# Flamingo block with six local-attention layers on eight cores: a new order of all passes, and four edits beside it

## The chip, the cores and the metric

The kernel runs on all 8 cores of one Trainium2 chip. There is no traffic between the cores: each works on one half of one sequence and reads its own copy of the weights. The metric is the device time in microseconds of the slowest core.

## The reference, cut to what matters

```python
x = x + tanh(g_xattn) * cross_attention(layernorm(x), context)     # 16 heads of 8, 256 tokens
h = layernorm(x)
for i in range(6):                                                  # DEPTH
    s = shift_tokens(h)                     # half of the columns come from the token before
    q, k, v = s @ Wqkv[i]                   # 128 -> 3 * 1024, 16 heads of 64
    q, k = rotary(l2norm(q) * qs), rotary(l2norm(k) * ks)
    a = softmax(8 * q @ k.T) @ v            # windows of 32 tokens: the own window and the one before
    h = a @ Wo[i] + h
    s = shift_tokens(h)
    n = (s - mean) / sqrt(var + 1e-5) * ln_g + ln_b
    up, gate = n @ W1[i] + b1               # 128 -> 2 * 341
    h = (up * gelu(gate)) @ W2[i] + b2 + h
x = x + tanh(g_ffn) * h
```

Everything is float32. There are 4 sequences of 256 tokens. A sequence is split over two cores; the second of each pair recomputes some windows so that no data need be exchanged.

## The kernel before, in words

A core holds the state transposed, features on the partitions and 256 tokens in the columns (`xs` ahead of attention, `xs1` ahead of the FFN). The 256 tokens are 8 windows ("slots") of 32. The cross-attention part comes first, written out by hand. Then each layer is done in two or three groups of windows (FIRST, MIDDLE, LAST). A pair (layer, group) is called a pass: (0,0), (0,1), (0,2), (1,1), (1,2) and so on up to (5,2), 13 passes. Two passes are under way at any time and alternate between two sets of PSUM banks; the next layer's projection of a group waits for that group's new state (`x_ready`).

A pass is a list of stages. On TensorE: `fill` (L662, the projections: one item for the queries and keys of a window, and one item for the values of two windows), `turn_qk` (L696, four transposes a window), `scores` (L710), `values` (L736, 128 matmuls of 32 rows in a pass of three windows), `out_project` (L772), `centre` and `variance` (L783, L798), `gate` and `up` (L814), `down` (L824). On ScalarE: `take`, `square`, `copy_qkT`, `exponents`, `copy_attT`, `deviation`, `load_gelu`, `feed`, `gelus`, `load_exp`. On VectorE: `square_sums`, `sines`, `unit`, `shift`, `sums`, `weigh`, `turn_probs` (one 32x32 block transpose over all of a pass's probabilities, L1245), `add_x1`, `normalise`, `inner`, `new_x`. On GpSimd: the rotary `tables`, `cosines`, `rotate`.

The order of the work on each engine is a plan written out as numbers. `STARTS` has a start time for each pass, and `WHEN` has for each stage and each kind of pass its offset from that start. Each engine issues its stages sorted by start plus offset (`ORDER`, L190, and `run`, L195); the numbers set the order alone, and what really holds an instruction back are its semaphore waits. The kinds (`KIND`, L78) let the passes from (3,1) to (4,2) share one row of offsets.

SyncE's queue issues all loads in one order (L431 to L475): the inputs (`in_a`, `in_w` with all weights of the cross attention, `in_b`, the mask, `in_c`), layer 0's weights and `Wqkv` of layer 1; then for each further layer `Wo`, the FFN's weights and, last, `Wqkv` of the layer after it. Each load waits for the last reader of the buffer that it overwrites: `load_qkv(layer)` for all projections of layer - 2, `load_out` for the out-projections of layer - 1, `load_ffn` for gate, up and down of layer - 1.

The FFN's input is made in three steps. `normalise` (VectorE, L1269) multiplies the centred values by the reciprocal deviation. `feed` (ScalarE, L1007) scales by `ln_g` and adds `ln_b`. Then `load_gelu` (L993) loads the table for `gelus`, behind `feed` in ScalarE's queue.

The cross attention ends in two halves of 128 tokens. `add_cross`, `norm_cross` and `start_x` (VectorE, L1175 to L1178) run for half 0 and then half 1 ahead of all stages of the passes; so do both `cross_deviation` (ScalarE, L923). TensorE turns the second half in front of the third projection item (L676).

Of the kernel before, what the change touches and what calls it, by code (L numbers as in the profile page):

```python
# [4 lines left out]
ALU = mybir.AluOpType  # L5
# [7 lines left out]
P = 128  # L13
# [31 lines left out]
WARM_UPS = 10  # L45
# [31 lines left out]

KIND = {at: n if n < 7 else max(6, n - 3) for n, at in enumerate(SEQUENCE)}  # L78
# [3 lines left out]
BEFORE = {at: max((a for a in SEQUENCE if a < at and SET[a] == SET[at]), default=None) for at in SEQUENCE}  # L82

# [16 lines left out]


def parts(name, at):

    if name == "fill":
        return len(fill_items(at))
    if name == "take_values":
        return len(value_items(at))
    if name in BY_SLOT:
        return len(FILLED[at])
    if name in BY_GROUP:  # L110
        return 1
    if name == "tables":
        return 2 if at[1] == MIDDLE and at[0] + 1 < DEPTH else 0
    return NCH if name in CHUNKED else 2 if name in BY_BANK else 1
# [3 lines left out]
STARTS = {(0, 0): 0, (0, 1): 2.51, (0, 2): 6.42, (1, 1): 32.516, (1, 2): 62.695, (2, 1): 81.653, (2, 2): 101.087,  # L118
          (3, 1): 118.56, (3, 2): 136.073, (4, 1): 153.587, (4, 2): 171.1, (5, 1): 188.613, (5, 2): 203.717}
WHEN = {  # L120
    "fill": [[0, 0.9, 11.88], [0, 0.9, 2.97, 10.27, 11.17], [0, 8.71, 9.61, 15.812, 18.09],
# [3 lines left out]
    "take_values": [[12.9], [11.665, 12.254], [21.71, 25.506], [16.544, 24.414, 30.073], [8.47, 18.487],  # L125
                    [10.226, 18.174], [6.525, 12.155], [6.535, 12.165], [13.984, 14.573], [6.469, 7.058]],
    "take": [[1.02, 1.92], [1.17, 1.92, 3.99], [1.74, 9.849, 10.63], [1.02, 4.04, 11.087, 11.987, 14.045],
             [1.02, 2.3, 4.635], [1.02, 1.92, 3.967, 6.466], [1.02, 1.92, 4.026], [1.02, 1.92, 4.036],
             [1.02, 1.92, 5.965], [1.02, 2.3, 4.74]],
    "square": [[2.48, 3.08], [2.48, 3.08, 5.05], [2.42, 11.75, 13.092], [6.28, 9.837, 12.547, 13.147, 14.725],  # L130
               [1.7, 2.98, 5.315], [2.48, 3.08, 4.647, 7.146], [2.48, 3.08, 4.706], [2.48, 3.08, 4.716],
               [2.48, 3.08, 6.645], [1.7, 4.14, 5.42]],
    "sines": [[1.7, 2.6], [2.16, 3.1, 8.18], [3.33, 11.062, 11.752], [2.15, 4.72, 12.215, 13.864, 17.684],
              [2.805, 5.41, 7.85], [2.137, 3.786, 6.546, 7.236], [2.196, 3.845, 6.975], [2.206, 3.855, 6.985],
              [3.285, 4.665, 6.645], [1.7, 3.11, 5.55]],
    "cosines": [[2.354, 3.614], [4.884, 6.144, 9.924], [11.008, 12.268, 13.528], [1.7, 4.72, 11.767, 13.027, 14.725],
                [1.7, 2.98, 5.5], [1.7, 4.34, 5.6, 8.12], [1.7, 4.34, 5.6], [1.7, 4.34, 5.6], [1.7, 2.96, 6.74],
                [1.7, 2.98, 6.76]],
    "rotate": [[4.874, 6.134], [7.404, 8.664, 11.304], [19.04, 20.3, 21.56], [3.08, 6.1, 15.985, 17.245, 18.505],
               [4.24, 6.76, 8.66], [3.08, 6.86, 9.38, 10.64], [3.08, 6.86, 8.12], [3.08, 6.86, 8.12],  # L140
               [4.22, 5.48, 8.12], [4.24, 5.5, 8.14]],
# [1257 lines left out]
```

## Time and profile before

| | us |
|---|---|
| median of 3 runs (lowest, highest) | 324.51 (322.33, 326.93) |
| the profiled execution | 324.22 |
| its span on the slowest core, core 7 | 322.4 |
| spans of the other cores | 309.0 to 320.4 |

The profile is that of core 7. Busy is the time in which an engine executes; an idle stretch in front of an instruction is put down to what released it, or to "issue" where the engine waited for nothing that the profile shows. The granted clock is TensorE's clock as a share of 2.4 GHz.

### The profile page before, as it was taken

Reading aid. Unit: us, or ns where it says so; the run is one execution under the profiler, and the core shown is the slowest. Engines: PE = TensorE matmul, PEld = TensorE weight load, DVE = VectorE, ACT = ScalarE, POOL = GpSimd, SP = SyncE. Lnnn points to the kernel's source line nnn. Section 1 sums busy time; section 2 is a strip of 40 time slices with the busy share of each in tenths; the row PEclk is TensorE's granted clock in tenths of the full one; section 3 lists DMA queues with packets and bytes.
Section 4 is the critical chain, followed back from the end, with each engine's and each line's share of the span. In section 5 each row is a group of like instructions: output and inputs, shape, how many; then the busy total and the mean of one; then the engine's idle time right before and its main releaser. Section 6 shows DMA issues by size and latency. Waiting matters only on the chain.

```text
span 322.4 us, 10431 instructions; the slowest of 8 cores (309.0 to 322.4 us)
## 1 busy us (share of the span) xinstructions
PE 249.8 (77%) x4469; PEld 162.5 (50%) x4469; DVE 202.0 (63%) x414; ACT 186.1 (58%) x363; POOL 131.8 (41%) x110
## 2 busy tenths in 40 slices
PE   6568766988976975977979788677886697886795
PEld 2445422466653652752737456256463483644583
DVE  2798159865469459258587675915859239568613
ACT  3435538544395484385775758618676266694275
POOL 3203519892066207507419190660725304553000
PEclk9955779795599799599999889959999677997998
DMA  6994000000000207000252003600028000220000
GB/s 169 327 285 149 0 1 3 2 3 4 0 2 2 68 21 247 2 2 2 69 154 115 0 4 92 235 8 2 2 69 230 37 2 2 68 72 2 2 2 14
DMA packets 13949, 19.90 MB, mean 62 GB/s; under 512 B 1680, under 2 KB 10448, under 8 KB 13776
## 3 DMA queue, kind: packets, MB, share of 16 engines
q1 hardware_dynamic: 13904, 19.24, 19.6%
q8 instruction: 36, 0.59, 0.7%
q14 instruction: 9, 0.07, 0.1%
HBM read 19.14 MB, written 0.10 MB: 60 GB/s over the span
## 4 chain that ended last, share of the span: by engine, by line
PE 52%; DVE 17%; ACT 15%; issue 11%; DMA 2%; POOL 2%; SPq 0%; DVEq 0%; ACTq 0%; POOLq 0%
PE ps L690 18%; PE ps L779 9%; PE ps L758 6%; PE ps L707 6%; ACT L993 3%; DVE xmax L1099 3%; ACT qkT L968 2%; PE ps L814 2%; DMA mask_u<-mask 2%; DVE gelu L1278 2%; PE ps L623 2%; PE ps L731 2%; DVE xs L1285 2%; DVE raw L1222 2%; DVE row_max L1220 2%
## 5 line engine op out<-in xcount | busy, mean ns | idle before, releaser
L523 POOL TENSOR_TENSOR by_cos<-raw,rot_cos 128x512 f32<-128x512 f32 x41 | 51.8, 1276 | 136.1 <-ACT raw L929 136.1
L690 PE MATMUL ps<-w_qkv,xs 128*32 128x512 f32 (+1 forms) x656 | 75.2, 561 | 26.7 <-issue 14.0
L532 POOL TENSOR_TENSOR by_sin<-by_sin,by_cos 128x512 f32<-128x512 f32 x41 | 51.6, 1275 | 1.6
L690 PEld LDWEIGHTS ps<-w_qkv,xs 128*32 128x32 f32 x656 | 19.3, 119 | 56.6 <-issue 37.3
L929 ACT COPY raw<-ps 128x512 f32<-128x512 f32 x41 | 24.0, 584 | 28.4 <-PE ps L690 28.3
L1210 DVE TENSOR_TENSOR by_sin<-by_sin,ps 128x512 f32<-128x512 f32 x41 | 26.7, 683 | 21.0 <-ACT ps L958 20.2
L968 ACT COPY qkT<-ps 128x512 f32<-128x512 f32 x41 | 23.3, 587 | 24.2 <-PE ps L707 23.9
L779 PEld LDWEIGHTS ps<-by_cos,w_o 128*128 128x128 f32 x208 | 32.2, 243 | 8.0 <-issue 7.8
L779 PE MATMUL ps<-by_cos,w_o 128*128 128x96 f32 (+2 forms) x208 | 34.3, 332 | 1.0 <-issue 0.8
L1201 DVE TENSOR_TENSOR by_sin<-ps,rot_sin 128x512 f32<-128x512 f32 x41 | 27.7, 679 | 6.7 <-ACT raw L929 6.4
L758 PE MATMUL ps<-raw,v_row 32*64 32x64 f32 (+1 forms) x1664 | 22.6, 241 | 11.0 <-issue 10.5
L758 PEld LDWEIGHTS ps<-raw,v_row 32*64 32x64 f32 x1664 | 20.5, 141 | 20.9 <-issue 11.5
L707 PE MATMUL ps<-in_a,by_sin 128*128 128x128 f32 x164 | 26.9, 304 | 4.2 <-DVE by_sin L1210 2.9
L707 PEld LDWEIGHTS ps<-in_a,by_sin 128*128 128x128 f32 x164 | 20.4, 157 | 12.8 <-DVE by_sin L1210 8.5
L1184 DVE TENSOR_REDUCE ps<-squares 128x8 f32<-128x512 f32 x41 | 26.3, 682 | 0.7 <-ACT squares L949 0.6
L949 ACT ACTIVATE squares<-raw 128x512 f32<-128x512 f32 x41 | 24.7, 628 | 0.5
L814 PE MATMUL ps<-ffn_in,w 128*128 128x96 f32 (+2 forms) x156 | 20.2, 281 | 1.5 <-ACT ffn_in L1007 1.5
L1269 DVE TENSOR_TENSOR normed<-ps,rstd 128x96 f32<-128x96 f32 (+2 forms) x13 | 3.3, 257 | 27.2 <-ACT rstd L990 27.2
L814 PEld LDWEIGHTS ps<-ffn_in,w 128*128 128x128 f32 x156 | 18.2, 189 | 4.0 <-ACT ffn_in L1007 3.0
L1220 DVE TENSOR_REDUCE row_max<-ps 128x6 f32<-128x384 f32 (+2 forms) x26 | 14.3, 551 | 9.1 <-PE ps L731 9.1
L981 ACT COPY by_cos<-ps 128x768 f32<-128x768 f32 (+2 forms) x13 | 10.4, 800 | 16.4 <-PE ps L758 16.4
L502 POOL TENSOR_TENSOR rot_cos<-in_c 128x768 f32<-128x768 f32 (+2 forms) x6 | 12.3, 2044 | 16.6 <-DVE q_grp L1115 16.5
(124 smaller groups left out, 382.1 us busy)
## 6 DMA issues: line engine op xcount, KB each, us to landing
w_qkv<-Wqkv SPq DMA_DIRECT2D x18, 512.0 KB, 7.3
w_o<-Wo SPq DMA_DIRECT2D x6, 512.0 KB, 4.0
in_c<-pack_c SPq DMA_DIRECT2D x1, 2048.0 KB, 12.4
w<-W SPq DMA_DIRECT2D x6, 341.0 KB, 4.1
w<-W SPq DMA_DIRECT2D x6, 192.0 KB, 4.7
in_w<-pack_w SPq DMA_DIRECT2D x1, 640.0 KB, 6.6
in_a<-pack_a SPq DMA_DIRECT2D x1, 320.0 KB, 3.5
in_b<-pack_b SPq DMA_DIRECT2D x1, 135.0 KB, 7.0
```

What stands on the lines that cost most here:

```text
L523: nc.gpsimd.tensor_tensor(by_cos[:, slot].rearrange("p (k h d) -> p k h d", k=2, d=HDIM), raw[:, slot].rearrange("p (k h d) -> p k h d", k ...
L532: nc.gpsimd.tensor_tensor(by_sin[:, slot], by_sin[:, slot], by_cos[:, slot], ALU.add).then_inc(rot_done.sem, 1)
L690: mm = nc.tensor.matmul(ps[WIN * q:WIN * q + WIN, FILL[n % 2], width * i:width * i + width], xs[:, WIN * slot:WIN * slot + WIN], weights[: ...
L707: mm = nc.tensor.transpose(ps[:, turn_bank(at, part), P * b:P * b + P], by_sin[:, slot, P * b:P * b + P], ident)
L758: mm = nc.tensor.matmul(ps[HDIM * odd:HDIM * odd + HDIM, banks[q], col:col + n_cols], v_row[rows, slot + 1, d:d + HDIM], turned[rows, odd, ...
L779: mm = nc.tensor.matmul(ps[:, ATT[SET[at]][0], T_Y:T_Y + n], w_o[:, a, :], attT(at)[:, n * a:n * a + n], start=(a == 0), stop=(a == 2 * QU ...
L814: mm = nc.tensor.matmul(ps[0:fs, ATT[SET[at]][up], P * j:P * j + n], w_1[:, f:f + fs], ffn_in[:, SET[at], 0:n], start=True, stop=True)
L949: nc.scalar.activation(squares[:, n % SQUARES], raw[:, FILLED[at][part], :], ACT.Square).then_inc(squared.sem, 1)
L968: nc.scalar.copy(qkT[:, slot + 1], ps[:, turn_bank(at, part), :].rearrange("p (b i) -> p b i", b=4))\
L1184: nc.vector.tensor_reduce(ps[:, ATT[SET[at]][1], col:col + 8], squares[:, n % SQUARES].rearrange("p (h d) -> p h d", d=HDIM), AX.X, ALU.ad ...
L1201: nc.vector.tensor_tensor(in_halves(by_sin[:, slot]), src[:, :, :, ::-1], table.to_broadcast([P, 2, PER_Q, 2, HDIM // 2]), ALU.mult).then_ ...
L1210: nc.vector.tensor_tensor(by_head, by_head, head_rows(ps[:, ATT[SET[at]][1], col:col + 8], HDIM), ALU.mult)\
```

## The change

- `STARTS` and `WHEN` are new, with one row of offsets for each of the 13 passes in place of the kinds. All engines' orders follow from them.
- `feed` goes: `normalise` on VectorE now makes a second instruction, a `tensor_scalar` that scales by `ln_g` and adds `ln_b`.
- Behind `down` of the passes (1,2) to (4,1) TensorE issues 27, 12, 23, 27, 6 and 30 "spacers", matmuls of one column with one weight column on constant zeros, 125 in all.
- `in_w` is loaded in two parts: the query weights (256 KB) ahead of `in_b` and the mask, the rest (384 KB) behind the mask. The query matmuls wait for the first part, the key matmuls for the second.
- On SyncE `load_qkv(layer + 1)` comes ahead of `load_out(layer)` and `load_ffn(layer)`.
- The second half of the cross attention's end (`add_cross(1)`, `cross_deviation(1)`, `norm_cross(1)`, `cross_turn(1)`, `start_x(1)`) becomes five stages of the plan, so that work of the passes (0,0) and (0,1) can come ahead of it.
- The probabilities are turned by one instruction a pass, as they were; the length of the warm-up matmuls gets a name, with the same 512 columns.

```diff
-KIND = {at: n if n < 7 else max(6, n - 3) for n, at in enumerate(SEQUENCE)}
+SPACERS = dict(zip(SEQUENCE, [0, 0, 0, 0, 27, 12, 23, 27, 6, 30, 0, 0, 0]))
...
-    "down": [[30.266], [38.604], [54.3], [47.128], [35.595], [35.198], [33.308], [31.317], [42.312], [31.318]],
+    "down": [[36.253], [38.623], [51.227], [44.249], [38.888], [36.839], [34.269], [33.569], [34.755], [35.455],
+             [32.194], [43.099], [32.335]],
...
             sp.dma_start(in_a[:], pack_a).then_inc(a_loaded, 16)
-            sp.dma_start(in_w[:], pack_w).then_inc(w_x_loaded, 16)
+            sp.dma_start(in_w[:, 0:B_WK], pack_w[:, 0:B_WK]).then_inc(w_q_loaded, 16)
             sp.dma_start(in_b[:], pack_b).then_inc(b_loaded, 16)
             sp.dma_start(mask_u8[:], mask.rearrange("(o s) -> o s", o=1).partition_broadcast(P)).then_inc(m_loaded, 16)
+            sp.dma_start(in_w[:, B_WK:], pack_w[:, B_WK:]).then_inc(w_x_loaded, 16)
             sp.dma_start(in_c[:], pack_c).then_inc(c_loaded, 16)
...
             for layer in range(1, DEPTH):
+                if layer + 1 < DEPTH:
+                    load_qkv(layer + 1)
                 load_out(layer)
                 load_ffn(layer)
-                if layer + 1 < DEPTH:
-                    load_qkv(layer + 1)
...
-            pe.wait_ge(w_x_loaded, 16)
+            pe.wait_ge(w_q_loaded, 16)
             pe.wait_ge(xnT_out, 1)
...
             pe.wait_ge(cT_out, 1)
+            pe.wait_ge(w_x_loaded, 16)
...
-                if n == 2:
-                    cross_turn(1)
...
                 mm.then_inc(down_mm.sem, 1)
+                for _ in range(SPACERS[at]):
+                    nc.tensor.matmul(ps[0:1, ATT[SET[at]][1], 0:1], still[:, 0:1], still[:, 0:1], start=True, stop=True)
...
-            def feed(at, _):
-
-                n = tokens(at)[1]
-                act.wait_ge(lcol_loaded[at[0] % 2], 16 * (at[0] // 2 + 1))
-                wait(act, normed_done, at)
-                nc.scalar.activation(ffn_in[:, SET[at], 0:n], normed[:, SET[at], 0:n], ACT.Identity,
-                                     bias=column(at[0], LN_B), scale=column(at[0], LN_G)).then_inc(ffnin_done.sem, 1)
...
                     .then_inc(normed_done.sem, 1)
+                dve.wait_ge(lcol_loaded[at[0] % 2], 16 * (at[0] // 2 + 1))
+                wait(dve, normed_done, at)
+                nc.vector.tensor_scalar(ffn_in[:, s, 0:n], normed[:, s, 0:n], column(at[0], LN_G), column(at[0], LN_B),
+                                        ALU.mult, ALU.add).then_inc(ffnin_done.sem, 1)
```

## Rows read from the trace of the kernel before

**Rows 1.** The page: the engines' busy time, and the granted clock in 40 slices.

```profile
PE 249.8 (77%) x4469; PEld 162.5 (50%) x4469; DVE 202.0 (63%) x414; ACT 186.1 (58%) x363; POOL 131.8 (41%) x110
...
PEclk9955779795599799599999889959999677997998
```

**Rows 2.** The page: the chain of work that ended last, by engine.

```profile
PE 52%; DVE 17%; ACT 15%; issue 11%; DMA 2%; POOL 2%; SPq 0%; DVEq 0%; ACTq 0%; POOLq 0%
```

**Rows 3.** Windows from projection to projection: length, busy PE, PEld, DVE, ACT, POOL; clock; DMA.

```profile
202.15:226.07 23.92, 17.13 (x324) 11.72 (x324) 12.94 (x26) 12.51 (x26) 10.98 (x8) 0.86 0.23 77
226.07:243.47 17.40, 14.01 (x325) 9.48 (x326) 12.86 (x26) 12.62 (x26) 7.49 (x6) 1.00 0.19 44
243.47:268.31 24.84, 18.17 (x325) 13.33 (x325) 12.94 (x26) 12.55 (x26) 7.44 (x6) 0.79 0.26 79
```

**Rows 4.** The page: the queue by which instructions are loaded (packets, MB).

```profile
q8 instruction: 36, 0.59, 0.7%
```

**Rows 5.** Timeline of PE: waits marked "issue" at values stages, and a values stage without one.

```profile
104.28 0.30 PE L758 MATMUL ps<-raw,v_row 32*64 32x32 f32 x2 [1.61 <-issue]
...
129.49 0.97 PE L758 MATMUL ps<-raw,v_row 32*64 32x64 f32 x43 [2.53 <-issue]
...
211.78 1.92 PE L690 MATMUL ps<-w_qkv,xs 128*32 128x256 f32 x13 [3.50 <-issue]
...
230.16 1.54 PE L758 MATMUL ps<-raw,v_row 32*64 32x32 f32 x128
...
252.92 0.65 PE L758 MATMUL ps<-raw,v_row 32*64 32x64 f32 x25 [4.13 <-issue]
```

**Rows 6.** One window as in rows 3; then the instruction queue's packets in 209 to 211.

```profile
207.00:209.00 2.00, 1.28 (x72) 0.76 (x64) 1.97 (x5) 1.37 (x2) 2.00 (x2) 1.00 0.99 397
...
q8 instruction: 1, 0.02, 2.9%
```

**Rows 7.** Timeline of PE and of SyncE: last projection of (2,2), issue of layer 4's Wqkv.

```profile
175.75 0.64 PE L690 MATMUL ps<-w_qkv,xs 128*32 128x256 f32 x8
...
201.45 1.50 SPq L443 DMA_DIRECT2D w_qkv<-Wqkv  x3
```

**Rows 8.** Timeline of the start: the waits behind the first loads.

```profile
8.77 0.29 DVE L1055 CAST squares<-mask_u 128x256 f32<-128x256 uint8 x1 [2.35 <-DMA mask_u<-mask]
...
10.00 1.93 ACT L885 ACTIVATE qkT<-ps,bq_keep,keep 128x256 fp32r<-128x256 f32 x4 [2.68 <-DVE bq_keep L1058]
```

**Rows 9.** Timeline: (0,1)'s first projection behind the second half of the cross attention.

```profile
49.44 1.92 PE L690 MATMUL ps<-w_qkv,xs 128*32 128x512 f32 x16 [1.43 <-DVE by_sin L1201]
```

**Rows 10.** Timeline of pass (3,2)'s FFN, at full clock.

```profile
238.39 0.26 DVE L1269 TENSOR_TENSOR normed<-ps,rstd 128x96 f32<-128x96 f32 x1 [2.16 <-ACT rstd L990]
238.75 0.47 ACT L1007 ACTIVATE ffn_in<-normed,lcol 128x96 f32<-128x96 f32 x1
239.23 1.28 ACT L993 ACT_TABLE_LOAD   x1
...
239.39 1.46 PE L814 MATMUL ps<-ffn_in,w 128*128 128x96 f32 x12
...
240.97 0.76 DVE L1278 SCALAR_TENSOR_TENSOR gelu<-ps,lcol,gelu 128x96 f32<-128x96 f32 x3 [0.33 <-ACT gelu L1014]
```

**Rows 11.** Timeline of PE in layer 0: down of (0,0), out-projection of (0,1), what follows.

```profile
81.27 1.54 PE L831 MATMUL ps<-gelu,w 128*128 128x64 f32 x6 [0.89 <-ACT by_cos L981]
82.61 3.67 PE L779 MATMUL ps<-by_cos,w_o 128*128 128x96 f32 x16
86.21 1.94 PE L690 MATMUL ps<-w_qkv,xs 128*32 128x512 f32 x8
88.08 0.66 PE L707 MATMUL ps<-in_a,by_sin 128*128 128x128 f32 x4
```

**Rows 12.** Timeline of PE: the scores of a pass; the first projection behind a down.

```profile
238.29 1.17 PE L731 MATMUL ps<-qkT 64*32 64x64 f32 x96
...
243.47 2.12 PE L690 MATMUL ps<-w_qkv,xs 128*32 128x512 f32 x16 [1.16 <-DVE xs L1285]
```

More of the change, by code:

```diff
@@ L111, in parts @@
         return 1
+    if name in SECOND:
+        return 1 if at == SEQUENCE[0] else 0
     if name == "tables":
@@ L130 @@
[L130 to L135, printed above, removed]
@@ L154 @@
-    "clamp": [[5.36], [7.93], [24.39], [17.434], [7.6], [8.736], [6.725], [6.735], [8.605], [7.05]],
-    "inverse_norms": [[7.06], [8.3], [25.006], [17.804], [7.97], [9.106], [7.114], [7.125], [9.304], [7.443]],
-    "scores": [[10.68], [16.282], [30.016], [23.794], [12.93], [14.846], [11.774], [11.784], [16.904], [11.839]],
-    "shift": [[12.12, 12.902], [17.992, 19.041], [31.726, 32.775], [25.894, 28.084], [14.64, 16.83],
-              [16.556, 17.605], [13.485, 15.675], [13.495, 15.684], [18.904, 22.404], [13.755, 14.804]],
@@ L189 @@
+    "add_second": [[0], [], [], [], [], [], [], [], [], [], [], [], []],
+    "deviate_second": [[1.75], [], [], [], [], [], [], [], [], [], [], [], []],
+    "norm_second": [[2.49], [], [], [], [], [], [], [], [], [], [], [], []],
+    "turn_second": [[4.56], [], [], [], [], [], [], [], [], [], [], [], []],
+    "start_second": [[4.99], [], [], [], [], [], [], [], [], [], [], [], []],
 }
-ORDER = {name: sorted(((STARTS[at] + WHEN[name][KIND[at]][part], at, part) for at in SEQUENCE for part in range(parts(name, at))))
+ORDER = {name: sorted(((STARTS[at] + WHEN[name][SEQUENCE.index(at)][part], at, part) for at in SEQUENCE for part in range(parts(name, at))))
@@ L540, in _ @@
             for _ in range(WARM_UPS):
-                nc.tensor.matmul(ps[:, 0, :], still[:, 0:P], still[:], start=True, stop=True)
+                nc.tensor.matmul(ps[:, 0, 0:WARM_WIDTH], still[:, 0:P], still[:, 0:WARM_WIDTH], start=True, stop=True)
             pe.wait_ge(a_loaded, 16)
@@ L857, in _, with turn_second @@
             cross_turn(0)
-            run({"fill": fill, "turn_qk": turn_qk, "scores": scores, "values": values, "out_project": out_project,
-                 "centre": centre, "variance": variance, "gate": gate, "up": up, "down": down})
+            def turn_second(at, _):
+                cross_turn(1)
+            run({"turn_second": turn_second, "fill": fill, "turn_qk": turn_qk, "scores": scores, "values": values,
+                 "out_project": out_project, "centre": centre, "variance": variance, "gate": gate, "up": up, "down": down})
             for t, g in enumerate((MIDDLE, LAST)):
@@ L922, in _, with deviate_second @@
                 copy_cross(t)
-            for t in range(TILES):
-                cross_deviation(t)
+            cross_deviation(0)
+            def deviate_second(at, _):
+                cross_deviation(1)
             def take(at, part):
@@ L1174, in _, with add_second, norm_second, start_second @@
                 scale_cross(t)
-            for t in range(TILES):
-                add_cross(t)
-                norm_cross(t)
-                start_x(t)
+            add_cross(0)
+            norm_cross(0)
+            start_x(0)
+            def add_second(at, _):
+                add_cross(1)
+            def norm_second(at, _):
+                norm_cross(1)
+            def start_second(at, _):
+                start_x(1)
             def square_sums(at, part):
```

153 lines of the change are left out of this document (92 added, 61 removed), and 16 rows, old and new, of the table WHEN.

## The prediction, on record before the result

> **What bounds the kernel now.** I read the page first: TensorE is busy 77% of the span, VectorE 63%, ScalarE 58%, and the granted clock falls to half in several places [rows 1]. So no engine is full. The chain that ended last goes through TensorE for 52% of the span, and through "issue" for 11% [rows 2]: stretches in which TensorE waits for nothing that the profile shows. Then I cut the span at the projections of successive passes. Pass (4,1) takes 17.40 us at full clock. Its neighbours (3,2) and (4,2), with the same instructions, take 23.92 and 24.84, at clocks of 0.86 and 0.79 [rows 3]. The timeline shows why: one wait "issue" of 3.50 and one of 4.13 us, both at a values stage; others of 2.53 and 1.61 stand in earlier passes [rows 5].
>
> What is waited for there? The instruction queue loaded 36 packets of 0.59 MB in all, 16 KB each [rows 4]. TensorE has 4469 matmuls and as many weight loads [rows 1], with its waits some 9240 instructions, so one packet is about 256 of them, nearly all TensorE's. A values stage of three windows is 128 matmuls and 128 weight loads in 1.54 us [rows 5]: it eats a whole packet. I numbered TensorE's instructions in the trace. The four waits stand in front of the instructions 2235, 3003, 5819 and 7099, which differ by 3, 11 and 5 times 256 exactly: they are the ends of packets. The wait of 1.61 fell outside the loads of Wqkv, the other three while the next layer's Wqkv came in. From 207 to 209 the DMA engines were 0.99 busy, and the instruction packet came only between 209 and 211 [rows 6]. After such a wait the clock is at half, so pass (3,2) loses not 3.50 but 6.52 (23.92 - 17.40), and (4,2) 7.44.
>
> **A rule against this reading.** The Trainium skill (Runtime: NRT & Kernel Launch, Instruction fetch mechanics) says that each engine fetches its next 16 KiB block on a queue of its own while it runs the present one, and that the crossing is mostly hidden. The block size agrees with rows 4; "mostly hidden" does not agree with the waits in rows 5. By the rule the third term below would be 0. The skill (DMA: Bandwidth & Descriptors, Queues, rings and completion order) also says that a DMA engine takes turns between queues packet by packet. By that an instruction packet would not sit behind a load, and moving the loads would change nothing; rows 6 speak against it.
>
> **The change part by part.** From the numbers in the new plan I take the order alone, no time. The sum is made against the profiled execution, 324.2 us (span 322.4 and 1.8 around it); the median of the runs, 324.5, is 0.3 above.
>
> 1. *Query weights first.* Ahead of the mask stand 320 + 256 + 135 KB instead of 1095. VectorE waited 2.35 us for the mask, and ScalarE behind it 2.68 for `bq_keep` [rows 8]; all that follows hangs on this chain. The rest of `in_w` lands later, but the key matmuls queue behind the query matmuls, and full keys are made only after three queries on VectorE. I take -2.0, ends 0 (the mask's load is bound by itself) and -2.4.
>
> 2. *Second half of the cross attention among the passes.* The first projection of (0,1) waited 1.43 us for a rotary product that stood on VectorE behind `start_x(1)` [rows 9]; now it stands ahead. The new order puts (0,2)'s projections further back, so I take half: -0.7, ends 0 and -1.4. The order of the second half's own chain is kept, and the windows that need it come later.
>
> 3. *Packets of instructions: spacers, new order, Wqkv earlier.* The three waits under a load cost 6.5, 7.4 and, for the one of 2.53 at the same ratio (6.5 / 3.5), 4.7: 18.6. The load of Wqkv now follows the last projection of a pass (l-1, LAST) instead of its down: for layer 4 at 176.4 instead of 201.45, 25 us earlier [rows 7]. I went through both orders counting instructions (16 a window of queries and keys, 8 a transposed window, 196 scores, 256 values, two a spacer; the 125 spacers are nearly one packet). In the new order packets still hold most of a values stage in (0,2), (1,1), (1,2), (2,1), (3,2) and (4,1). The spacers mostly move the end of the packet into the projections behind the values, where TensorE waits for ScalarE's copy anyway. So three waits stay at 1.61 [rows 5] less a cover of 0.6, +3.0. Of the four loads, the one for layer 3 begins at the end of (1,2)'s last projection, just ahead of (1,2)'s values: one hit. It carries 1536 KB where load and FFN weights together had 2069, so 0.75 of 6.5: +4.9. The load for layer 5 may meet another; those for 2 and 4 fall into stretches whose packet is long there. Sum -10.7, ends 0 (the waits only move) and -18.6.
>
> 4. *Scaling on VectorE.* ScalarE's `feed` (0.47) ran from 238.75 to 239.22, then the table load from 239.23, then the gelus [rows 10]. Now the table load starts when `rstd` is done, at 238.4. VectorE's second instruction follows the first: at its 0.26 plus the gap of 0.10 it ends near 239.0, so gate and up start 0.2 earlier. Gelu no longer ends last; `inner` (240.97, which waited 0.33 for gelu) then waits for up, which ends at 239.39 + 1.46 - 0.2 = 240.65. That is -0.27 for a pass. Two chains of passes alternate, so each layer's gain counts once: 6 x 0.27 = -1.6, ends 0 and -3.5 (13 times). VectorE's 0.26 x 13 fall into the 2.16 us that it sits idle for `rstd` [rows 10]; without that cover they cost 3.4. Behind the added wait stands the next pass's `shift`, which waits for scores that end at 239.46 [rows 12].
>
> 5. *New order in the first layers.* Between the copy for (0,1)'s out-projection and (0,2)'s turns stood down of (0,0), 1.34 to the next start, and the first projection of (1,1), 1.87, both at half clock and on the chain [rows 11]. In the new order both go behind the turns, and that projection behind the scores too; (1,1) has slack, since its later projections wait for (0,1)'s new state. -3.2, ends 0 and -4.3 (another projection of 1.06 goes the same way). In the later passes the stages keep their sequence but for a projection or a pair of VectorE stages. I cost that at 0, ends -1.2 and +1.2 a pass, the length of the one wait in front of a projection [rows 12].
>
> 6. *Spacers' own time.* No row shows a matmul of one column. Scores follow each other every 12 ns (1.17 / 96) [rows 12], 128-column transposes every 165 ns (0.66 / 4) [rows 11]. Near the first, 30 spacers take 0.4 us; they lie in the 1.16 us in which TensorE waits for the new state [rows 12]. I take 0, ends 0 and +3.8 (30 x 0.165 - 1.16) a pass. The Trainium skill (TensorE: Matmul & The Clock Gate, Wait — 56ns, not 53.3ns?) puts small matmuls at no less than about 25 ns; an estimate by that is 0.75 us, hidden as well.
>
> Sum: 324.2 - 2.0 - 0.7 - 10.7 - 1.6 - 3.2 = 306.0.
>
> **The rivals.**
> - *The waits only move (chance 0.17).* The third term is 0, because the rule of the hidden fetch holds and the "issue" is something else, or because every earlier load meets a values stage again. For it: the new order still has six packets full of values. Against: three of four loads meet one now. 324.2 - 7.5 = 316.7, half of it inside 2%.
> - *The clock comes back too (0.20).* Two slices at 73 to 89 us are at half clock [rows 1], and there the out-projection took 3.67 [rows 11]. With TensorE on 52% of the chain, 16 us at half cost 16 x 0.5 x 0.52 = 4.2. If the better order fills them, no load is met (-4.9) and the scaling counts twice (-1.6): 295.3.
> - *Slower: the clock falls in every pass (0.11).* Pass (3,2) without its wait took 20.42, 3.0 more than (4,1): that is what half clock costs. If the new order opens a long enough gap on TensorE in each pass from (1,2) to (5,1), the six that do not have it now pay 18 us, and what the waits give back goes the same way: 316.7 + 18 = 334.7. From three such passes on it is slower than now, from five on by over 2%. Against: pass (4,1) holds full clock with the same waits in front of its projections.
>
> **How the numbers follow.** The forecast has 0.52: 306, on its own between 300 and 313. The range leaves out the slow rival and a little of the fast one: 292 to 322. A measurement of this kernel can tell about 2% from no change, that is 318 to 331. Faster gets the forecast, the fast rival and a third of the moved waits, 0.78; the rest of these and the weak ends of the others are "same", 0.12; slower is the slow rival but for its weak end, 0.10.
>
> **What would show it.** Right, step by step: VectorE's mask cast near 6.7 instead of 8.77; the first projection 2 us earlier; no "issue" wait above 2 us at values of (1,1), (3,1), (4,1); at most one such wait, near (1,2)'s values, with a load under way; 37 instruction packets; inner 0.27 nearer to `rstd`; the passes from (2,2) to (4,2) all near 17.5 to 18.5 at clocks near 1.00. Wrong: waits of 3 us at other packets' ends, half clock in passes that are now clean, a projection that waits for spacers, or the first turns of (0,2) at 88.08 [rows 11] less no more than the start's gain.

## The result and the profile after

The changed kernel takes 309.99 us (median of 4 runs, 307.87 to 310.91) against 323.42 of the kernel before beside it: a ratio of 0.960 [0.951, 0.969], faster by 4.0%. The forecast was 306.0 (5.6%) in a range of 292 to 322. The profiled execution took 310.91, on core 6 with a span of 309.1.

First the page: busy time, granted clock, instruction queue, chain by engine.

```profile
PE 251.7 (81%) x4590; PEld 164.2 (53%) x4594; DVE 208.7 (68%) x427; ACT 181.0 (59%) x350; POOL 132.2 (43%) x110
...
PEclk9955598995569599989999979999899998995599
...
q8 instruction: 37, 0.61, 0.8%
...
PE 56%; DVE 20%; ACT 13%; issue 7%; DMA 2%; POOL 2%; SPq 0%; DVEq 0%; POOLq 0%
```

Against [rows 1, 2, 4]: "issue" fell from 11% to 7% of the chain, there are 37 packets as forecast, and from 108 to 278 us no slice of the clock is below 0.7. But the slices from 70 to 93 us are still at half or little more, and on this core the clock is at half once more from 278 to 294 us. The passes (3,2), (4,1) and (4,2), cut as in [rows 3]:

```profile
198.57:216.35 17.78, 14.91 (x351) 10.25 (x352) 13.87 (x28) 12.47 (x25) 11.00 (x8) 0.99 0.30 100
216.35:235.31 18.96, 15.99 (x335) 10.07 (x332) 12.57 (x28) 11.60 (x24) 7.48 (x6) 0.92 0.18 50
235.31:252.89 17.58, 14.79 (x354) 10.36 (x354) 13.33 (x27) 12.39 (x25) 7.48 (x6) 1.00 0.05 15
```

23.92 and 24.84 are gone. The middle one is 18.96 where it was 17.40, and its clock 0.92, because there is now a wait in it. The timeline of TensorE on core 6 has these waits "issue" in the values stages of (0,1), (1,1), (3,2) and (5,1) and in the projection behind (1,2)'s values, besides one of 1.10 among the spacers of (3,1); they answer to [rows 5]:

```profile
80.97 1.07 PE L799 MATMUL ps<-raw,v_row 32*64 32x32 f32 x52 [1.95 <-issue]
...
128.04 0.71 PE L799 MATMUL ps<-raw,v_row 32*64 32x64 f32 x43 [1.16 <-issue]
...
149.16 1.05 PE L731 MATMUL ps<-w_qkv,xs 128*32 128x512 f32 x3 [0.41 <-issue]
...
223.67 0.65 PE L799 MATMUL ps<-raw,v_row 32*64 32x64 f32 x36 [1.70 <-issue]
...
284.50 1.21 PE L799 MATMUL ps<-raw,v_row 32*64 32x32 f32 x62 [0.60 <-issue]
```

That such waits are the ends of packets can be read from all traces of this case. Number TensorE's matmuls, weight loads and waits on each core of the 14 profiles: all 620 waits "issue" of more than 0.5 us that stand inside a stage fall within four instructions of one place in 256. Most of those in front of a stage's first matmul do not (639 of 735); they stand in both kernels, so "issue" in the chain is not packets alone.

The new hit expected behind a load near (1,2) is the third line, and it cost 0.41 here and 0 to 1.51 on the eight cores, not 4.9. The first line is the one that was not expected (1.95 to 3.04 on the eight cores). Here is the load around it, the DMA engines' busy share in 40 slices of 78 to 80 us and the packet that came in that stretch (there was none in 74 to 78):

```profile
DMA  6996969979799999999797695668042101501001
...
q8 instruction: 1, 0.02, 2.9%
```

Layer 2's Wqkv was issued at 73.86, the engines are busy until 79.2, the instruction packet comes at the end of that, and TensorE goes on at 80.97. The same picture as [rows 6], in a place where the kernel before had no load. It is not the same on every core. On core 3 the packet came at 74.52, in the middle of the load, and TensorE still waited; the lines are the packet in 74 to 75 us, the next two windows as in [rows 3] with the DMA share last but one, and the wait:

```profile
q8 instruction: 1, 0.02, 5.6%
...
75.00:76.00 1.00, 0.00 (x0) 0.00 (x0) 1.00 (x3) 0.65 (x1) 0.00 (x0) 0.50 0.93 361
76.00:77.00 1.00, 0.00 (x1) 0.00 (x1) 0.69 (x2) 0.00 (x0) 0.00 (x0) 0.50 0.83 332
...
77.00 1.06 PE L799 MATMUL ps<-raw,v_row 32*64 32x32 f32 x52 [2.06 <-issue]
```

Where the time went by passes. Each number is the median, over the eight cores of one profiled execution, of a stretch from the first projection of a pass to that of another; the last stretch runs to TensorE's last matmul. The execution of the kernel before was one of the slower ones, 324.22 us where the medians of its later batches are 320.81 to 322.55, so its row may be 2 to 3 us too long in all.

| run | first projection at | (0,0) to (1,1) | (1,2) to (5,1) | (5,2) | ratio of the times |
|---|---|---|---|---|---|
| before | 43.9 | 74.5 | 158.5 | 35.9 | 1 |
| after | 44.1 | 74.0 | 146.9 | 35.6 | 0.960 |
| e1 before, packets shifted | 45.4 | 68.3 | 153.8 | 39.5 | 0.992 |
| e2 after, no spacers | 43.3 | 74.8 | 154.1 | 36.4 | 0.988 |
| e3 after, Wqkv late | 42.5 | 69.9 | 151.9 | 34.6 | 0.968 |
| e4 after, old order, no spacers | 44.0 | 74.7 | 148.9 | 35.7 | 0.979 |
| e5 after, layer 2's Wqkv held | 44.2 | 71.6 | 147.9 | 35.6 | 0.952 |
| e6 after, spacers in front | 45.2 | 78.4 | 147.2 | 35.4 | 0.977 |
| e7 after, scaling on ScalarE | 44.4 | 71.9 | 150.3 | 36.9 | 0.966 |
| e8 before, Wqkv early | 45.0 | 77.4 | 151.0 | 35.6 | 0.982 |
| e9 as e5, with 12 more spacers | 44.1 | 69.3 | 146.7 | 35.7 | 0.951 |
| e10 after, second half ahead | 44.9 | 74.5 | 147.2 | 35.4 | 0.961 |
| e11 after, mask first | 47.4 | 74.4 | 148.0 | 35.6 | 0.966 |
| e12 after once more | 44.3 | 74.6 | 147.2 | 35.2 | 0.960 |

All of the gain lies from (1,2) to (5,1): 158.5 to 146.9. Nothing that these medians resolve was gained before, where three terms of the forecast lie.

### The profile page after: what moved, and what is told of

It is laid out like the page before. It is cut to its first block, busy times and chain, and to the rows that moved or that the text cites. A ratio compares the mean times of both kernels' runs of the same rounds, so it can differ in the third digit from the quotient of the medians.

```text
span 309.1 us, 10679 instructions; the slowest of 8 cores (300.1 to 309.1 us)
## 1 busy us (share of the span) xinstructions
PE 251.7 (81%) x4590; PEld 164.2 (53%) x4594; DVE 208.7 (68%) x427; ACT 181.0 (59%) x350; POOL 132.2 (43%) x110
## 4 chain that ended last, share of the span: by engine, by line
PE 56%; DVE 20%; ACT 13%; issue 7%; DMA 2%; POOL 2%; SPq 0%; DVEq 0%; POOLq 0%
PE ps L731 15%; PE ps L820 8%; PE ps L799 7%; PE ps L748 6%; PE ps L855 5%; PE ps L772 4%; DVE xmax L1140 3%; ACT qkT L1017 3%; ACT L1059 2%; PE ps L666 2%; DMA mask_u<-mask 2%; DVE raw L1294 2%; DVE row_sum L1280 2%; PE ps L764 2%; PE ps L872 2%
## 5 line engine op out<-in xcount | busy, mean ns | idle before, releaser
L731 PE MATMUL ps<-w_qkv,xs 128*32 128x512 f32 (+1 forms) x656 | 72.7, 552 | 12.2 <-DVE xs L1338 6.2
L731 PEld LDWEIGHTS ps<-w_qkv,xs 128*32 128x32 f32 x656 | 18.6, 115 | 39.3 <-issue 24.4
L820 PEld LDWEIGHTS ps<-by_cos,w_o 128*128 128x128 f32 x208 | 29.0, 221 | 10.0 <-issue 9.8
L799 PEld LDWEIGHTS ps<-raw,v_row 32*64 32x64 f32 x1664 | 21.9, 156 | 22.4 <-DVE raw L1294 15.9
L799 PE MATMUL ps<-raw,v_row 32*64 32x64 f32 (+1 forms) x1664 | 23.9, 256 | 12.0 <-DVE raw L1294 6.5
L820 PE MATMUL ps<-by_cos,w_o 128*128 128x96 f32 (+2 forms) x208 | 30.9, 309 | 2.4 <-ACT by_cos L1030 2.1
```

Of the source, the lines that this page charges most:

```text
L731: mm = nc.tensor.matmul(ps[WIN * q:WIN * q + WIN, FILL[n % 2], width * i:width * i + width], xs[:, WIN * slot:WIN * slot + WIN], weights[: ...
L799: mm = nc.tensor.matmul(ps[HDIM * odd:HDIM * odd + HDIM, banks[q], col:col + n_cols], v_row[rows, slot + 1, d:d + HDIM], turned[rows, odd, ...
L820: mm = nc.tensor.matmul(ps[:, ATT[SET[at]][0], T_Y:T_Y + n], w_o[:, a, :], attT(at)[:, n * a:n * a + n], start=(a == 0), stop=(a == 2 * QU ...
```

## The experiments

All were timed in five rounds beside the kernel before, in three batches (e1 to e4, e5 to e8, e9 to e12).

**e1: the kernel before with its packets shifted.** 64 one-column matmuls behind the warm-ups, 128 instructions:

```diff
+            for _ in range(64):
+                nc.tensor.matmul(ps[0:1, 0, 0:1], still[:, 0:1], still[:, 0:1], start=True, stop=True)
             pe.wait_ge(a_loaded, 16)
```

> The kernel before with 64 one-column matmuls on zeros (128 instructions) put behind the warm-ups, where TensorE waits for the first input; nothing else is changed, so every end of an instruction packet falls 128 instructions earlier in the program. Theory of the packets: the waits of 1.61, 2.53, 3.50 and 4.13 us at values of (0,2), (1,1), (3,1) and (4,1) go, since the ends now fall after 127, 109, 139 and 80 instructions of these stages and those packets are asked for ahead of the load of Wqkv; new ones come where the end falls after 140 to 240 instructions: (2,1) under a load (2.5 to 3.5 us), (3,2), (4,2) and (5,2) without one (1 to 1.7 us each). Net 6 to 14 us faster than before (ratio 0.96 to 0.98), 36 or 37 packets. Rival (the waits marked issue are something else, and the gain of the change is its order of stages): no change, ratio within 0.995 to 1.005, the same four waits.

0.992 [0.988, 0.995]: a gain, but less than half of what was expected. TensorE's timeline on core 6 shows new waits, in the values of (2,1), in a scores stage and in the values of the last pass:

```profile
162.97 0.46 PE L760 MATMUL ps<-raw,v_row 32*64 32x64 f32 x30 [3.30 <-issue]
...
193.91 0.33 PE L733 MATMUL ps<-qkT 64*32 64x64 f32 x11 [2.23 <-issue]
...
296.46 0.46 PE L760 MATMUL ps<-raw,v_row 32*64 32x64 f32 x29 [2.25 <-issue]
```

The shift did what it should: pass (4,2) fell from 22.6 to 17.6, and (0,0) to (1,1) from 74.5 to 68.3. But the end of another packet now stood late in (2,1)'s values, under layer 3's load, and (2,2) rose from 17.3 to 22.9; the last pass rose from 35.9 to 39.5. So the ends of packets make the waits, and moving all of them by the same number mostly exchanges which stages pay.

**e2: no spacers.**

```diff
-SPACERS = dict(zip(SEQUENCE, [0, 0, 0, 0, 27, 12, 23, 27, 6, 30, 0, 0, 0]))
+SPACERS = dict(zip(SEQUENCE, [0] * 13))
```

> The changed kernel without its 125 spacers. Theory of the packets: up to (1,2) nothing changes; then the ends fall after 167 instructions of values in (2,2) and after 223 in (4,1), where they now fall after 89 and 33, while (3,2) gets one after 108 in place of 186. So a wait of about 1 us at values of (2,2), one of about 1.6 at (4,1), and the present 1.70 at (3,2) goes: 0 to 4 us slower than the changed kernel (ratio to before 0.96 to 0.975). Rival (spacers work by holding the clock up or do nothing): no new waits at (2,2) and (4,1), the same ratio as the changed kernel, or a lower granted clock in the passes (2,1) to (4,2) with no waits.

0.988 [0.985, 0.990]: the spacers are worth 2.8%, well over half of the whole gain. The theory was too low. Of the waits that it named, the one at (2,2)'s values came (0.30 to 1.44 on the eight cores), the one at (4,1)'s did not, and (3,2)'s went; the largest, 2.61 to 3.51, stood where none was expected, in gate of (2,1). Passes (2,2) and (3,1) grew, from 18.4 to 22.3 and from 16.9 to 19.1. The timeline of TensorE there:

```profile
173.17 1.17 PE L772 MATMUL ps<-qkT 64*32 64x64 f32 x96
174.30 0.46 PE L855 MATMUL ps<-ffn_in,w 128*128 128x96 f32 x2
177.37 2.03 PE L855 MATMUL ps<-ffn_in,w 128*128 128x96 f32 x10 [2.61 <-issue]
```

and the DMA engines in 174 to 176 us, in 40 slices, with the instruction packet in that stretch:

```profile
DMA  7989978979975995998999999798785203203102
...
q8 instruction: 1, 0.02, 3.0%
```

A packet ends behind the scores, two matmuls into gate, while layer 4's Wqkv comes in (issued at 170.04). With the spacers the same end stands 54 instructions earlier (27 spacers lie ahead of it), inside the scores; in the changed kernel the packet for it comes in 172 to 174, ahead of the load's data, and the next in 178 to 180, behind it. TensorE has no "issue" wait between:

```profile
175.99 1.17 PE L772 MATMUL ps<-qkT 64*32 64x64 f32 x96
177.09 1.46 PE L855 MATMUL ps<-ffn_in,w 128*128 128x96 f32 x12
179.05 0.88 PE L872 MATMUL ps<-gelu,w 128*128 128x96 f32 x6 [0.50 <-DVE gelu L1331]
179.86 0.44 PE L876 MATMUL ps<-still 128*1 128x1 bf16 x12
```

**e3: Wqkv loaded late again**, behind `Wo` and the FFN's weights, all else as changed:

```diff
             for layer in range(1, DEPTH):
-                if layer + 1 < DEPTH:
-                    load_qkv(layer + 1)
                 load_out(layer)
                 load_ffn(layer)
+                if layer + 1 < DEPTH:
+                    load_qkv(layer + 1)
```

> The changed kernel with the load of Wqkv back behind the load of the FFN weights on SyncE. Theory of the packets under load: the load then runs during the projections and values of the next layer's first passes again; where a packet is asked for in it, the wait becomes 2.5 to 4 us. By the count of instructions the packets that end in values of (1,1) (after 235) and (4,1) (after 33, asked for in front of the projections) are asked for in that time: 1 to 3 us more at (1,1), 1 to 4 at (4,1), with half clock behind them; 3 to 8 us slower than the changed kernel (ratio to before 0.97 to 0.985). Rival (the place of the load is worth nothing, since packet queues take turns): the same waits as in the changed kernel, ratio 0.955 to 0.965.

0.968 [0.963, 0.973], slower than the change by less than a point, with overlapping intervals. The table says why: (1,2) to (5,1) lose 5.0 us (waits at out-projections, (2,2) 21.1), and (0,0) to (1,1) gain 4.1. The line that answers to 80.97 above, without a load under way:

```profile
72.53 0.77 PE L799 MATMUL ps<-raw,v_row 32*64 32x32 f32 x52 [1.00 <-issue]
```

Same place in the stage, 52 matmuls left, 1.00 instead of 1.95; no core has more than 1.00. This made the early load of layer 2's Wqkv the suspect for the missing gain.

**e4: all edits but the new order and the spacers.** The plan is that of the kernel before, the second half's stages stand ahead of the passes, and the scaling has VectorE's place of `normalise`:

```diff
-SPACERS = dict(zip(SEQUENCE, [0, 0, 0, 0, 27, 12, 23, 27, 6, 30, 0, 0, 0]))
+SPACERS = dict(zip(SEQUENCE, [0] * 13))
-    "fill": [[0, 0.9, 2.54], [0, 1.2, 2.89, 5.65, 8.149], [0, 0.9, 2.566, 11.001, 13.811],
+WHEN = {'fill': [[0, 0.9, 11.88],
...
+ 'add_second': [[-3.0], [], [], [], [], [], [], [], [], [], [], [], []],
```

> All edits of the change but the order and the spacers: the stages stand in the order of the kernel before on every engine (the second half of the cross attention ahead of all passes too), with the scaling on VectorE, the query weights first and Wqkv early. Theory that the order itself gives little and the early load most: packets end almost where they did before the change (one instruction earlier), but the packets at values of (1,1), (3,1) and (4,1) are asked for outside the load, so their waits fall from 2.53, 3.50 and 4.13 to 1 to 1.7 us and the half clock behind them goes: 8 to 13 us faster than before (ratio 0.96 to 0.975). Rival (the order is the gain): ratio 0.985 to 1.0, the waits still above 2 us or the passes from (2,2) to (4,2) still above 18 us without them.

0.979 [0.975, 0.982]. With e2: the new order without spacers (0.988) is no better than the old one with the same edits (0.979), and from (1,2) to (5,1) 5.2 us longer. The new order brings something only with the spacers that were fitted to it. Spacers fitted to the old order were not tried, so whether the reordering is needed at all is open.

**e5: layer 2's Wqkv held** until the out-projection of (0,1):

```diff
             def load_qkv(layer):
+                if layer == 2:
+                    sp.wait_ge(y_mm.sem, y_mm.after((0, 1)))
```

> The changed kernel, but the load of layer 2's Wqkv also waits for the out-projection of (0,1), so that it begins near 82 instead of 74 us. Theory (the gains of the start and of the first layers were eaten because this load holds up the instruction packet that ends in the values of (0,1)): the issue wait there falls from 1.95 to 2.8 us to about 1.0, the clock from 76 to 84 us rises from 0.50 to about 0.9, the passes from (0,0) to (1,1) take 69 to 70 us together instead of 75, and the time is 303 to 306 us with a before of 321 (ratio 0.94 to 0.955). Rival (the new order itself makes the first layers slow, the load has nothing to do with it): 75 us and a ratio of 0.96 as in the changed kernel.

0.952 [0.946, 0.959], in the range of the theory, though the interval overlaps that of the change: (0,0) to (1,1) fell to 71.6, where 69 to 70 was expected. The wait at (0,1)'s values is 0.66 or less on all cores. The clock did not come back as expected, though; on core 6 it stays low in the same stretch:

```profile
76.00:84.00 8.00, 6.98 (x152) 6.63 (x151) 4.42 (x11) 3.08 (x7) 0.00 (x0) 0.51 0.01 2
```

**e6: the end of the packet moved instead of the load.** 50 one-column matmuls in front, 78 behind down of (0,0), 256 instructions together, so that only the ends between move.

```diff
-SPACERS = dict(zip(SEQUENCE, [0, 0, 0, 0, 27, 12, 23, 27, 6, 30, 0, 0, 0]))
+SPACERS = dict(zip(SEQUENCE, [78, 0, 0, 0, 27, 12, 23, 27, 6, 30, 0, 0, 0]))
...
+            for _ in range(50):
+                nc.tensor.matmul(ps[0:1, 0, 0:1], still[:, 0:1], still[:, 0:1], start=True, stop=True)
             pe.wait_ge(a_loaded, 16)
```

> The changed kernel with 50 one-column matmuls ahead of the cross attention and 78 behind down of (0,0): 100 and 156 instructions, 256 in all, so only the packet ends between the two move. The end in the values of (0,1) comes after 52 instead of 152 of its 257 instructions, all later ends stay. The load from 74 to 80 us stays. Theory (a load costs only where a packet ends late in a values stage): the wait there goes or falls under 0.5 us, the passes from (0,0) to (1,1) take 69 to 71 us, ratio 0.94 to 0.955. Rival (the load itself slows TensorE, wherever the packet ends): 75 us, 0.96; with the spacers' own time on the path (128 x 25 ns = 3.2 us), 0.97.

0.977 [0.970, 0.983]: slower than all three numbers, a miss. TensorE on core 6:

```profile
64.17 0.79 PE L801 MATMUL ps<-raw,v_row 32*64 32x32 f32 x55
66.62 0.66 PE L801 MATMUL ps<-raw,v_row 32*64 32x32 f32 x41 [1.67 <-issue]
...
79.73 2.15 PE L801 MATMUL ps<-raw,v_row 32*64 32x32 f32 x128
...
89.78 2.09 PE L878 MATMUL ps<-still 128*1 128x1 bf16 x78
```

The wait at (0,1)'s values is gone with the load in place (third line), which speaks for the theory. But the shift put an end into the values of (0,0), where scores and values follow each other without a pause: 1.67 us with the DMA engines idle. The clock is then at 0.50 from 70 to 86 us, and 78 spacers stand on the path. The run cannot tell the theories apart by its time: the new places of the ends had been worked out for one stage and not for the others.

**e7: the scaling back on ScalarE**, in front of `load_gelu`:

```diff
+            def feed(at, _):
...
+                nc.scalar.activation(ffn_in[:, SET[at], 0:n], normed[:, SET[at], 0:n], ACT.Identity,
+                                     bias=column(at[0], LN_B), scale=column(at[0], LN_G)).then_inc(ffnin_done.sem, 1)
...
-                nc.vector.tensor_scalar(ffn_in[:, s, 0:n], normed[:, s, 0:n], column(at[0], LN_G), column(at[0], LN_B),
-                                        ALU.mult, ALU.add).then_inc(ffnin_done.sem, 1)
```

> The changed kernel with the scaling back on ScalarE, nothing else. By the prediction's term (0.27 us once a layer) it is 1.6 us slower than the changed kernel, by its upper end 3.5: a ratio of 0.965 to 0.971 where the changed kernel stands at 0.960. Rival (another engine ends last at inner, or the time is lost again before the next pass): 0.957 to 0.963, no difference.

0.966 [0.961, 0.972] where the change has 0.960: slower by about 1 to 2 us, with overlapping intervals. Pass (3,1) in the changed kernel, from `normalise` to `inner`:

```profile
193.56 0.26 DVE L1318 TENSOR_TENSOR normed<-ps,rstd 128x96 f32<-128x96 f32 x1 [1.93 <-ACT rstd L1039]
193.93 0.33 DVE L1322 TENSOR_SCALAR ffn_in<-normed,lcol 128x96 f32<-128x96 f32 x1
194.56 1.46 PE L855 MATMUL ps<-ffn_in,w 128*128 128x96 f32 x12
...
196.06 0.76 DVE L1331 SCALAR_TENSOR_TENSOR gelu<-ps,lcol,gelu 128x96 f32<-128x96 f32 x3 [0.24 <-PE ps L855]
```

and with the scaling on ScalarE:

```profile
189.25 0.26 DVE L1327 TENSOR_TENSOR normed<-ps,rstd 128x96 f32<-128x96 f32 x1 [1.92 <-ACT rstd L1040]
189.61 0.47 ACT L1057 ACTIVATE ffn_in<-normed,lcol 128x96 f32<-128x96 f32 x1 [0.39 <-DVE normed L1327]
...
190.25 1.46 PE L856 MATMUL ps<-ffn_in,w 128*128 128x96 f32 x12
...
191.83 0.76 DVE L1336 SCALAR_TENSOR_TENSOR gelu<-ps,lcol,gelu 128x96 f32<-128x96 f32 x3 [0.33 <-ACT gelu L1064]
```

From `normed` to gate it is 1.00 in both: VectorE's instruction is shorter (0.33 for 0.47), but gate follows its end after 0.30 instead of 0.17. What is left is that gelu no longer ends last: `inner` starts 2.50 behind `normed` instead of 2.58. In e7 (1,2) to (5,1) took 150.3 instead of 146.9, and (0,0) to (1,1) 71.9 instead of 74.0; neither follows from 0.08 a pass, and no run shows where they come from.

**e8: the kernel before with SyncE's order alone** (Wqkv ahead of `Wo` and the FFN's weights, the reverse of e3's edit).

> The kernel before with SyncE's order alone: Wqkv ahead of Wo and the FFN's weights. Theory (loaded packet ends cost): the 18.6 us of the three loaded waits go where the load leaves them, and new ones come where a load begins behind the last projection; from the run with all edits but order and spacers (0.979), which holds this edit, I expect 0.98 to 0.99 and waits under 1.7 us at the values of (3,1) and (4,1), a longer one in (0,1). Rival (the waits only move, or the other edits made that run's gain): 0.995 to 1.005.

0.982 [0.975, 0.989]. From (1,2) to (5,1) 158.5 became 151.0, so the earlier loads are worth 7.5 us there without any new order. The rival that the waits only move is out. And the same load for layer 2 hits the same stage here, at (0,1)'s values: 1.95 to 5.12 on the eight cores, where the kernel before has at most 1.55. Core 1 at (0,1)'s and at (4,1)'s values (the kernel before has 2.76 on this core at (4,1)'s):

```profile
81.34 1.06 PE L758 MATMUL ps<-raw,v_row 32*64 32x32 f32 x51 [3.75 <-issue]
...
245.86 0.44 PE L758 MATMUL ps<-raw,v_row 32*64 32x64 f32 x25 [1.39 <-issue]
```

**e9: e5 with 12 spacers behind the variance of (0,0)**, so that all later ends come 24 instructions earlier.

```diff
                     .then_inc(var_mm.sem, 1)
+                if at == (0, 0):
+                    for _ in range(12):
+                        nc.tensor.matmul(ps[0:1, ATT[SET[at]][1], 0:1], still[:, 0:1], still[:, 0:1], start=True, stop=True)
```

> The changed kernel with layer 2's Wqkv held as in the run before, and 12 spacers behind the variance of (0,0): every later packet end comes 24 instructions earlier in its stage, in the values of (0,1) after 128 instead of 152 instructions, (1,1) 211 for 235, (3,1) 117 for 141, (3,2) 162 for 186, (5,1) 110 for 134, and (1,2), (2,1) and (4,1) after 6 to 9. Theory (without a load a wait is as long as the end is late in the stage): the waits at the values of (1,1), (3,2) and (5,1), 1.15 to 1.45, 1.4 to 2.0 and 0.6 to 1.6 us with the load held alone, each fall by some 0.3 us (24 instructions x 12 ns), nothing new comes; ratio 0.945 to 0.952. Rival (the waits do not depend on the place in the stage, or the ends at 6 to 9 cost a wait of their own): 0.953 to 0.96.

306.72 us (304.89 to 307.87), 0.951 [0.946, 0.956]. Beside it in the same batch the changed kernel (e12) took 309.63 (307.53 to 310.72): this version is 2.9 us faster, 0.9%, and the fastest median of all. (0,0) to (1,1) took 69.3. The wait at (3,2)'s values, 1.70, is gone on all cores. The one at (1,1), 1.22 to 1.76, did not shrink, against the theory; the one at (5,1) is 0.43 to 1.17, where e5 has 0.62 to 1.83; and a new one of up to 2.11 stands in the projection behind (1,2)'s values, at the end of layer 3's load. Since e5 has 0.952 without the 12 spacers, the time shows the gain of the held load and nothing of theirs.

**e10: the second half back ahead of the passes.**

```diff
-    "add_second": [[0], [], [], [], [], [], [], [], [], [], [], [], []],
+    "add_second": [[-3.0], [], [], [], [], [], [], [], [], [], [], [], []],
...
-    "turn_second": [[4.56], [], [], [], [], [], [], [], [], [], [], [], []],
+    "turn_second": [[1.7], [], [], [], [], [], [], [], [], [], [], [], []],
```

> The changed kernel with the five stages of the second half put back ahead of all work of the passes, turned in front of the third projection item. By the prediction's second term it is 0.7 us slower than the changed kernel (0 to 1.4): 0.960 to 0.965 where that stands at 0.960, and the first projection of (0,1) waits about 1.4 us again. Rival (what is gained there is lost again before (0,2)'s values): no difference, or a faster run, 0.953 to 0.960.

0.961 [0.957, 0.966] beside e12's 0.960 [0.955, 0.965]: 310.61 against 309.63, not told apart. The wait itself is back, 1.47 on all eight cores; core 1:

```profile
49.04 4.37 PE L731 MATMUL ps<-w_qkv,xs 128*32 128x256 f32 x32 [1.47 <-DVE xs L1186]
```

but (0,0) to (1,1) took 74.5, as in e12 (74.6). What the change saves at that wait is lost again before (1,2).

**e11: the mask's load first.**

```diff
+            sp.dma_start(mask_u8[:], mask.rearrange("(o s) -> o s", o=1).partition_broadcast(P)).then_inc(m_loaded, 16)
             sp.dma_start(in_a[:], pack_a).then_inc(a_loaded, 16)
...
-            sp.dma_start(mask_u8[:], mask.rearrange("(o s) -> o s", o=1).partition_broadcast(P)).then_inc(m_loaded, 16)
```

> The changed kernel with the mask's load issued first, at 0.74 instead of 2.11 us. Theory of the prediction's first term (the bytes ahead of the mask hold it up): the mask's cast starts below 5.7 us, the scaled queries 2.5 us or more earlier than 9.43. Rival (the load takes its 6.1 us from issue to landing whatever is ahead): the cast at 6.9 to 7.1, the queries 1.2 earlier. In either case 0 to 1.4 us of the time, 0.955 to 0.96, since the first projection did not come earlier when the queries did.

0.966 [0.961, 0.972], 1.3 us slower than e12 with overlapping intervals; neither expected a loss. VectorE's first instructions:

```profile
6.93 0.29 DVE L1076 BATCH_NORM_STATS2 xstat<-in_a 128x6 f32<-128x128 f32 x1 [5.68 <-DMA in_a<-pack_a]
...
9.02 0.29 DVE L1096 CAST squares<-mask_u 128x256 f32<-128x256 uint8 x1
```

The 32 KB of the mask, 128 packets of 256 bytes, held back the 320 KB behind them: `in_a` is there at 6.93 instead of 4.09, of which 0.43 is its later issue. The mask itself landed 4.7 us after its issue, but the cast stands behind work on `in_a` in VectorE's order and started at 9.02. The first projection came 3.1 us later than in e12.

**e12: the changed kernel once more**, beside e9 to e11.

> The changed kernel itself, beside the three others on the same chip: 0.955 to 0.965. If holding layer 2's Wqkv (0.952) is worth what its trace says, this run is 2 to 4 us above that; if it was the spread between batches, they agree.

0.960 [0.955, 0.965], as in the first measurement, so the 0.952 of e5 is not a difference between batches.

## Why the prediction was right, and where it failed

The direction and the mechanism of the main term (ends of packets in short-instruction stages, lengthened by loads) were right, and the time lay inside the range. The sum of the terms owes part of its closeness to errors that cancel. It foresaw -18.2 us, and 4.0% of 324.2 is 13.0. By its own terms:

1. *Query weights first, -2.0: nothing reached the passes.* The mask's cast starts at 8.19 (was 8.77) and the scaled queries at 9.43 (was 10.00) [rows 8]:

```profile
8.19 0.29 DVE L1096 CAST squares<-mask_u 128x256 f32<-128x256 uint8 x1 [1.93 <-DMA mask_u<-mask]
...
9.43 1.93 ACT L931 ACTIVATE qkT<-ps,bq_keep,keep 128x256 fp32r<-128x256 f32 x4 [2.26 <-DVE bq_keep L1099]
```

   The step that failed is the reason given, that the mask waits for the bytes ahead of it, "320 + 256 + 135 KB instead of 1095": with 1095 KB there the mask landed 6.7 us after its issue, with 711 KB 6.1, and with nothing there (e11) 4.7, so most of that is the mask's own load. The 0.57 that was gained is not seen at the first projection (43.9 and 44.1); the cores' spread there, 42.4 to 45.4, would hide it.

2. *Second half among the passes, -0.7:* the wait of 1.43 [rows 9] went, as said; its worth is 0 to 1.4 and not resolved (e10).

3. *Packets, -10.7: near the total, but wrong in its parts, so partly luck.* From (1,2) to (5,1) the passes lost 11.6 us, the scaling's share included. The earlier loads alone give 7.5 (e8), and with all other edits but order and spacers it is 9.6 (e4). The new order takes 5.2 of them back (154.1 in e2 against 148.9 in e4, which differ in the plan alone), and the spacers give 7.2 (146.9). The prediction had neither the cost of the order nor a share for the spacers. Two statements failed. The hit forecast at (1,2), 4.9, cost 0 to 1.51. And "those for 2 and 4 fall into stretches whose packet is long there" is false for layer 2, whose load meets the end in (0,1)'s values (1.95 to 4.15 us in the two profiles of the changed kernel), and true for layer 4 only because of the spacers. The count had left (0,1) out: on core 7, from which the rows were read, no wait stands there, while cores 0 to 4 of the same execution have 0.51 to 1.55. Core 3:

```profile
76.42 0.76 PE L758 MATMUL ps<-raw,v_row 32*64 32x32 f32 x51 [1.55 <-issue]
```

   The count also went by values stages alone, though the wait of 3.50 [rows 5] stands three matmuls into the projection behind (3,1)'s values, and a packet that ends behind the scores, in gate, costs as much (e2).

4. *Scaling on VectorE, -1.6:* the mechanism was right (`inner` waits for up, not for gelu), the size 0.08 a pass instead of 0.27, since gate starts no earlier. For 13 passes that is 1.0, and e7 is 1 to 2 us longer; that its (1,2) to (5,1) is 3.4 longer remains unexplained.

5. *New order in the first layers, -3.2: eaten by the load.* Down of (0,0) and the projection of (1,1) do stand behind the turns now, which begin at 86.51 instead of 88.08 [rows 11], but the out-projection is still at half clock:

```profile
83.02 3.70 PE L820 MATMUL ps<-by_cos,w_o 128*128 128x96 f32 x16 [0.98 <-ACT by_cos L1030]
86.51 1.91 PE L748 MATMUL ps<-in_a,by_sin 128*128 128x128 f32 x8
```

   With layer 2's load out of the way, (0,0) to (1,1) takes 69.3 (e9), 69.9 (e3) or 71.6 (e5), 2.9 to 5.2 less than before; the terms 2 and 5 had foreseen 3.9. In the kernel before the same load adds 2.9 (e8). So the size of these terms looks fair, and the load of the third term is the likeliest thing that took them. It is not proved: with the load in place, executions of nearly the same program gave 71.9 (e7) to 74.6 (e12).

6. *Spacers' own time, 0:* right. 30 of them take 0.89 and 6 take 0.29, so each further one takes 25 ns, twice the 12 ns of the row I went by. The Trainium skill's figure of about 25 ns for small matmuls (TensorE: Matmul & The Clock Gate, Wait — 56ns, not 53.3ns?) is what the trace shows for the spacers; the scores with their 12 ns [rows 12] lie below it. Spacers can hold the end of a packet too: behind down of (3,1) the wait among them is 0.26 to 1.10. They lie in the wait for the new state, of which 0.29 is left behind the 30:

```profile
251.76 0.89 PE L876 MATMUL ps<-still 128*1 128x1 bf16 x30
252.94 3.13 PE L731 MATMUL ps<-w_qkv,xs 128*32 128x512 f32 x16 [0.29 <-DVE xs L1338]
```

Of the rivals, "the waits only move" fell with e8 and e2, though e1 shows that a blind shift mostly does just that. "The clock comes back too" did not happen in the first layers, and the slow one did not at all: (3,1) and (3,2) hold 16.9 and 17.3 as medians. What stays open is when the clock falls between 66 and 84 us. It is at half in part of that stretch on all cores of the kernel before and of the changed one, with and without the load (e5), while three of the eight cores of e3 kept it for all but some 4 us, and six of the eight in e1.

The rule that the prediction argued against, that the crossing to the next instruction block is mostly hidden (the Trainium skill, Runtime: NRT & Kernel Launch, Instruction fetch mechanics), holds for most of the 37 packets. It does not hold where a packet ends in a stretch in which about 256 instructions pass in 2 us: the waits there reach 2.8 us without a load (2.25 in e1's last pass, with the DMA engines 0.02 busy, and 2.80 at (3,2)'s values on core 4 of e12) and 5.12 with one (e8). [rows 6] had been read as speaking against turns between queues; core 3 above, where the packet came in the middle of a load, does not bear that out. That a load lengthens these waits is shown (e3, e5, e8); how it does so is not.

## What to carry to other kernels

Where stages of small tiles take some 256 instructions in 2 us or less, count TensorE's instructions and see in which stage each packet ends: a few dozen one-column matmuls in a gap move all later ends, and were worth 2.8% here, while the reordering without them lost time against the old order (e2, e4). Look at several cores, since the same end waits on one and not on another. Count every short-instruction stage, scores and gate as well as values, and write beside each end which loads are issued just ahead of it; when a load is moved, list the ends that it now meets, not only those that it leaves. Any edit that adds or removes instructions shifts all ends behind it, so such edits have to be measured with the ends put back.

## What the hardware showed that was not expected

- An instruction wait needs no load: with the DMA engines idle, scores followed at once by values gave 1.67 us (e6), and the same end in (0,1) gave at most 1.00 without a load (e3), 1.95 to 4.15 under one (after, e12).
- Under a load the instruction packet comes late, on some cores only as the load ends: packets in 174 to 176 (e2) and 78 to 80 us (after), both on core 6, came as the engines' share fell from 0.99. The Trainium skill (DMA: Bandwidth & Descriptors, Queues, rings and completion order) says that the engines take turns between queues. Core 6 shows no such turn, but core 3 agrees with it: there the packet came at 74.52, and the engines stayed 0.93 and 0.83 busy for two more microseconds (after).
- A broadcast of 32 KB in packets of 256 bytes, put first, delayed the 320 KB behind it by 2.8 us (e11).
